# A decoder's first cross attention: query projection by seven block products, and two halves of two groups

**Profile.** How to read it: one execution, slowest core, us unless ns; L and a number is a source line. 1 busy time by engine, 2 the same in 40 slices (tenths; PEclk the granted TensorE clock), 3 DMA queues, 4 the chain that set the end, 5 groups by cost and what they waited for, 6 DMA issues and landing times.

```text
span 3580.8 us, 43559 instructions
## 1 busy us (share of the span) xinstructions
PE 3460.8 (97%) x15948; PEld 2313.5 (65%) x15976; DVE 2088.7 (58%) x3587; ACT 1136.6 (32%) x2075; POOL 1147.8 (32%) x1188
## 2 busy tenths in 40 slices
PE   7999999999999999988999889999999999999997
PEld 5665667766776677666888766665665565555554
DVE  6784444444444444455777878744454336888875
ACT  3443322222222222222111134424343334444430
POOL 4555343434344443433233345510011101121211
PEclk9999999999999999999999999999999999999999
DMA  5001000000000000000000200011010000111101
GB/s 187 30 1 42 1 30 1 30 1 30 1 30 30 1 30 1 13 16 1 24 13 24 54 26 13 1 50 37 18 37 21 26 18 24 36 47 36 48 18 47
DMA packets 88943, 97.93 MB, mean 27 GB/s; under 512 B 24448, under 2 KB 63744, under 8 KB 88096
## 3 DMA queue, kind: packets, MB, share of 16 engines
q1 hardware_dynamic: 88736, 95.14, 8.7%
HBM read 90.94 MB, written 4.19 MB: 27 GB/s over the span
## 4 chain that ended last, share of the span: by engine, by line
PE 89%; DVE 7%; issue 2%; ACT 1%; POOL 1%; DMA 0%; SPq 0%; DVEq 0%; POOLq 0%; another core or an unknown queue 0%; ACTq 0%
PE pp L1812 37%; PE ou L1969 11%; PE ou L1812 6%; PE sc L1812 5%; PE ou L2093 5%; PE pp L2013 5%; PE ou L2062 5%; PE sc L1895 3%; PE tr L1913 3%; PE ou L1930 2%; PE ou L1948 2%; PE sc L1902 1%; PE sc L1884 1%; DVE small L1703 1%; DVE X L1713 1%
## 5 line engine op out<-in xcount | busy, mean ns | idle before, releaser
L1812 PE MATMUL pp<-HT,W 128*128 128x512 f32 (+1 forms) x3392 | 1096.7, 477 | 21.4 <-DMA W<-hd_v 10.1
L1812 PEld LDWEIGHTS pp<-HT,W 128*128 128x128 f32 x3392 | 544.1, 193 | 474.4 <-issue 459.8
L1081 POOL TENSOR_TENSOR E<-E,small 128x512 f32<-128x512 f32 x256 | 264.6, 1055 | 1073.1 <-DVE small L1487 1073.1
L1053 POOL TENSOR_TENSOR SW<-SW,AUX 128x512 f32<-128x512 f32 x160 | 203.9, 1274 | 381.7 <-ACT SW L1218 381.6
L1217 ACT ACTIVATE SW<-pp 64x512 f32<-64x512 f32 x160 | 95.2, 595 | 656.8 <-PE pp L1812 656.7
L1812 PE MATMUL ou<-W,OT 128*128 128x512 f32 x640 | 285.4, 593 | 0.6 <-ACT OT L1369 0.6
L1223 ACT ACTIVATE E<-E 128x512 f32<-128x512 f32 x256 | 160.2, 629 | 376.6 <-DVE E L1596 375.4
L1536 DVE TENSOR_TENSOR QT<-pp,AUX 128x512 f32<-128x512 f32 x128 | 88.1, 689 | 304.8 <-ACT SW L1218 304.8
L1812 PEld LDWEIGHTS pp<-W,HT 128*128 128x128 f32 x1792 | 234.2, 191 | 16.3 <-issue 15.8
L1812 PE MATMUL pp<-W,HT 128*128 128x128 f32 (+1 forms) x1792 | 237.8, 290 | 0.0
L1594 DVE TENSOR_REDUCE small<-sc 128x8 f32<-128x512 f32 (+1 forms) x256 | 175.9, 687 | 89.4 <-PE sc L1884 43.7
(11 more groups left out here) (203 smaller groups left out, 5537.9 us busy)
## 6 DMA issues: line engine op xcount, KB each, us to landing
W<-cross_q SPq DMA_DIRECT2D x8, 1024.0 KB, 5.5
W<-cross_o SPq DMA_DIRECT2D x8, 1024.0 KB, 8.5
W<-cross_q SPq DMA_DIRECT2D x8, 768.0 KB, 4.8
W<-cross_o SPq DMA_DIRECT2D x8, 768.0 KB, 7.3
X<-x_tok SPq DMA_DIRECT2D x4, 1024.0 KB, 14.9
HT<-ctx_T SPq DMA_DIRECT2D x4, 1024.0 KB, 15.7
HT<-ctx_T SPq DMA_DIRECT2D x16, 256.0 KB, 5.0
out<-X SPq DMA_DIRECT2D x4, 1024.0 KB, 4.3
```

The source lines that it names most:

```text
L1053: pool.tensor_tensor(sw3, sw3, sinv, ALU.mult).then_inc(s_swsin, 1)
L1081: pool.tensor_tensor(e3, e3, rinv[:, n % 4, 0:blocks].unsqueeze(2).to_broadcast([P, blocks, 512 // blocks]), ALU.mult).then_inc(s_prob, 1)
L1812: ins = pe.matmul(ps, lhsT, rhs, start=i == 0, stop=i == len(pairs) - 1)
```

**Old kernel.**

| | before |
|---|---|
| median of 3 runs, us | 3583.14 (3580.61 to 3583.88) |
| profiled execution, us | 3582.57 |
| its span, us | 3580.8 |
| PE (TensorE matmul) busy | 3460.8 us, 97% |
| DVE (VectorE) busy | 2088.7 us, 58% |
| ACT (ScalarE) busy | 1136.6 us, 32% |
| POOL (GpSimd) busy | 1147.8 us, 32% |
| mean granted TensorE clock | 0.988 |

**Task.**

```python
q = (x @ Wq).reshape(nb, q_len, 32, 128).transpose(0, 2, 1, 3)     # Wq: 512 x 4096
k = (ctx @ Wk).reshape(nb, q_len, 8, 128).transpose(0, 2, 1, 3)    # Wk: 512 x 1024
v = (ctx @ Wv).reshape(nb, q_len, 8, 128).transpose(0, 2, 1, 3)
q = q * cos + rotate_half(q) * sin                                 # cos, sin by position_ids
k = k * cos + rotate_half(k) * sin
k, v = repeat(k, 4, axis=1), repeat(v, 4, axis=1)
scores = where(mask == 0, -1e9, einsum('bhqd,bhkd->bhqk', q, k) / sqrt(128))
y = einsum('bhqk,bhkd->bhqd', softmax(scores), v)
x = layernorm(x + y.transpose(0, 2, 1, 3).reshape(nb, q_len, 4096) @ Wo)
```

**Change tried.** The query projection of a task becomes seven block products of 256 columns (Strassen) in place of four products of 512 columns; three are in the first part, four in the third. Their sums of weights and of inputs are made by GpSimd; VectorE adds the products into the four blocks of q, ScalarE copies the first, and the rope is applied to each finished block. The tasks run in two halves of two groups, so each of the 8 sets of weights is loaded twice, with the output weights loaded apart. The context of a half lies in one half of its buffer, and the sums of inputs in the other. The output D(n-1) comes ahead of the scores B(n+1).

```diff
-PARTS = {CROSS0: [[("q", 0)], [("k", 0)], [("q", 1), ("q", 2), ("q", 3), ("v", 0)]],
+PARTS = {CROSS0: [[("q", 0), ("q", 1), ("q", 2)], [("k", 0)],
+                  [("q", 3), ("q", 4), ("q", 5), ("q", 6), ("v", 0)]],
-STAGES = [(0, HD16, 1), (1, CROSS0, 8), (2, "ffn0", FSETS), (3, HD16, 1), (4, CROSS1, 8), (5, "ffn1", FSETS)]
+STAGES = [(0, HD16, 1), (1, CROSS0, 16), (2, "ffn0", FSETS), (3, HD16, 1), (4, CROSS1, 8), (5, "ffn1", FSETS)]
...
+            elif what == "q":
+                readers = (("act",), ("dve",), ("act", "dve"), ("dve",), ("dve",), ("dve",), ("dve",))[i]
...
+            elif kind == CROSS0:
+                tasks[stage] = [Task(stage=stage, kind=kind, group=2 * half + t, sub=s, wset=wset + 8 * half + s,
+                                     last_set=s == 7, first=(half == 0 and s == 0 and t == 0))
+                                for half in range(2) for s in range(8) for t in range(2)]
...
             self.turn(u)
+            if n:
+                self.output(c[n - 1], list(range(TILES)))
             if n + 1 < len(c):
                 self.scores(c[n + 1].units[0])
             else:
                 self.add("FC")
             if n:
-                self.output(c[n - 1], list(range(TILES)))
                 self.finish_norm()
+            if n == 2:
+                self.turn_norms(0)
...
+        def q_part(c, h):
+
+            return QT[:, 4 * h:4 * h + 4, 2 * c:2 * c + 2, :]
+
+        Q_DONE = {2: (0, 0), 4: (1, 1), 5: (1, 0), 6: (0, 1)}
...
+            def query_weight_sums(wset):
...
+                pool.tensor_tensor(t[0], a21, a22, ALU.add).then_inc(s_qsum, 1)
+                pool.wait_ge(s_qsum, 4 * n + 1)
+                pool.tensor_tensor(t[1], t[0], a11, ALU.subtract).then_inc(s_qsum, 1)
+                pool.tensor_tensor(t[2], a11, a21, ALU.subtract).then_inc(s_qsum, 1)
+                pool.wait_ge(s_qsum, 4 * n + 2)
+                pool.tensor_tensor(t[3], a12, t[1], ALU.subtract).then_inc(s_qsum, 1)
...
+                        if task.kind == CROSS0 and what == "q" and i in (4, 5, 6):
+                            act.wait_ge(by_dve["pp"], u.dve)
+                            act.wait_ge(s_rope, r - 1)
+                            src = q_part(*Q_DONE[i])
+                            sw = SW[:, r % 2, :].rearrange("p (b j s) -> p b j s", b=4, j=2)
+                            act.activation(sw[0:64], src[64:P], ACT.Copy)
+                            act.activation(sw[64:P], src[0:64], ACT.Copy).then_inc(s_qswap, 1)
+                            continue
...
+                        if task.kind == CROSS0 and what == "q" and i == 0:
+                            act.activation(q_part(1, 0), block_of(ps[:, :]), ACT.Copy).then_inc(by_act["pp"], 1)
...
+                        if task.kind == CROSS0 and what == "q" and i != 2:
+                            c21, c12, c22 = q_part(1, 0), q_part(0, 1), q_part(1, 1)
+                            dst, other = {1: (c12, c21), 3: (c22, c12), 4: (c22, c22), 5: (c21, c12), 6: (c12, c12)}[i]
+                            dve.wait_ge(full["pp"], u.n + 1)
...
+                            dve.tensor_tensor(dst, other, block_of(ps[:, :]), ALU.add).then_inc(by_dve["pp"], 1)
+                            if i >= 5:
+                                times_cos(i - 1)
+                            if i == 6:
+                                times_cos(6)
+                            continue
...
+                    if task.kind == CROSS0:
+                        n = task.wset - first_set
+                        a11, a12, a21, a22 = q_blocks(wq)
+                        b11, b12, b21, b22 = x_blocks(task.group)
+                        s, t = q_sums(n), cross_sums(task.group)
+                        pairs = ((a11, b11), (s[1], t[:, 1]), (a12, b21), (s[2], t[:, 2]), (s[0], t[:, 0]),
+                                 (a22, t[:, 3]), (s[3], b22))
...
+                        if what == "q" and task.kind == CROSS0:
...
+                            a, b = pairs[i]
+                            fresh = i not in (2, 5, 6)
+                            for j in range(2):
+                                for c in range(2):
+                                    ins = pe.matmul(ps[:, j * 256:(j + 1) * 256], a[:, c, j * P:(j + 1) * P], b[:, c, :],
+                                                    start=fresh and j == 0 and c == 0, stop=True, skip_group_check=True)
```

More of the change, by code:

```diff
@@ L196, in project @@
             rope = None
-            if task.kind == CROSS0 and what != "v":
+            if task.kind == CROSS0 and (what == "k" or what == "q" and i in (2, 4, 5, 6)):
                 rope = self.ropes
@@ L716, in w1_blocks, with q_sums, q_blocks, cross_sums @@
             return [w1[:, 2 * r:2 * r + 2, c * P:(c + 1) * P] for c in range(2) for r in range(2)]
+        def q_sums(n):
+            if n == 0:
+                return [SUM[:, k] for k in range(4)]
+            flat = (VR[:, 0, 512:1024], VR[:, 1, 512:1024], PT[:, 1, 0:512], PT[:, 1, 512:1024])
+            return [b.rearrange("p (c n) -> p c n", c=2) for b in flat]
+        def q_blocks(wq):
+            return [wq[:, 2 * r:2 * r + 2, c * 256:(c + 1) * 256] for c in range(2) for r in range(2)]
+        def cross_sums(group):
+            at = 2 * GT + group % 2 * GT
+            return HT[:, :, at:at + GT].rearrange("p k (c n) -> p k c n", c=2)
+        def q_part(c, h):
+            return QT[:, 4 * h:4 * h + 4, 2 * c:2 * c + 2, :]
+        Q_DONE = {2: (0, 0), 4: (1, 1), 5: (1, 0), 6: (0, 1)}
         def held_of(group):
-            buf = VB[:, group, :] if group < 2 else VR[:, group - 2, 512:1024]
+            buf = VB[:, group % 2, :]
             return buf.rearrange("p (i n) -> p i n", i=2)
@@ L786, in decoder_kernel @@
         s_osw = sem("output_weight_sums_ready")
+        s_wo = [sem("output_weights_even_loaded"), sem("output_weights_odd_loaded")]
+        s_qsum = sem("query_weight_sums_ready")
+        s_xbs = sem("cross_input_block_sums_ready")
+        s_qswap = sem("query_block_halves_swapped")
+        s_qcos = sem("query_block_times_cos")
         s_held = sem("held_sum_added")
@@ L813, in set_kind @@
                 if w < sets:
-                    return stage, kind, w % 4 if kind == CROSS1 else w
+                    return stage, kind, w % 4 if kind == CROSS1 else w % 8 if kind == CROSS0 else w
                 w -= sets
@@ L822, in decoder_kernel @@
             _, kind, sub = set_kind(w)
-            parts = 2 + (sub < 3) + (sub % 2 == 0) if kind == CROSS1 else 2 if kind == "ffn0" else 4 if w else 6
+            parts = (2 + (sub < 3) + (sub % 2 == 0) if kind == CROSS1 else 2 if kind == "ffn0"
+                     else 3 if kind == CROSS0 else 4 if w else 6)
             dma_count[w % 2] += 16 * parts
             loaded[w] = dma_count[w % 2]
+        cross0_sets = [w for w in range(n_sets) if set_kind(w)[1] == CROSS0]
+        first_set = cross0_sets[0]
+        hd_tasks = [t for t in cross_tasks if t.stage == 0]
         stage3 = [t for t in cross_tasks if t.stage == 3]
@@ L834, in blocked, with half_table, block_of @@
             return ap.rearrange("p (g k) -> p g k", g=n)
+        def half_table(table, group, h):
+            at = group * GT + h * 256
+            return blocked(table[:, at:at + 256], 4).unsqueeze(2).to_broadcast([P, 4, 2, SEQ])
+        def block_of(ps):
+            return ps.rearrange("p (j b s) -> p b j s", j=2, b=4)
         def read(eng, ring, *uses):
@@ L878, in _, with load_set @@
                 sp.dma_start(dst, consts[name]).then_inc(s_const, 16)
-            def load_set(w):
+            def load_set(w, output=False):
                 stage, kind, sub = set_kind(w)
@@ L895, in load_set @@
                     width, head = 512, P
+                    s_o = s_wo[w % 2]
+                    if output:
+                        sp.dma_start(o, do[sub * width:(sub + 1) * width, :].rearrange("(j p) n -> p j n", p=P)).then_inc(s_o, 16)
+                        return
                 else:
@@ L907, in load_set @@
                 sp.dma_start(v, dv[:, sub * head:(sub + 1) * head].rearrange("(c p) n -> p c n", p=P)).then_inc(s, 16)
-                sp.dma_start(o, do[sub * width:(sub + 1) * width, :].rearrange("(j p) n -> p j n", p=P)).then_inc(s, 16)
+                if kind != CROSS0:
+                    sp.dma_start(o, do[sub * width:(sub + 1) * width, :].rearrange("(j p) n -> p j n", p=P)).then_inc(s, 16)
             def load_codes(m):
@@ L961, in _ @@
             for c in range(KC):
[L962 removed]
+                sp.dma_start(HT[:, c, 0:2 * GT], ctx_T[c * P:(c + 1) * P, 0:2 * GT]).then_inc(s_ctx, 16)
             for st in steps:
@@ L968, in _ @@
                     load_set(1)
+                    load_set(1, output=True)
+                if st.kind == "MASK":
+                    sp.wait_ge(full["pp"], hd_tasks[-1].quarters[-1].kv.n + 1)
+                    load_set(2)
```

(148 more changed lines are left out.)

2 lines of the change are left out of this document (1 added, 1 removed).

**Forecast.** TensorE was taken as the limit of the changed stage. Per task -1.95 + 2.2 + 0.4 = +0.65 us; 32 tasks +21 us, plus 4 us, gave 3608 us, range 3572 to 3630.

**Effect.** Slower: a run takes 3.2% more time than it did.

The changed kernel took 3697.26 us (3696.70 to 3698.14, 4 runs) against 3582.14 us (now the median of 4 runs of the kernel before): 1.0321 times the time before, 95% interval 1.0304 to 1.0339. It is 115 us slower, where 26 us slower had been forecast.

The account below looks back on a forecast made before the run.

Parts of the forecast that it names:

- about 62 us that the products were to save: Query projection on TensorE: seven half-width products at 12.14 us replace four at 14.1, saving 1.95 us in each of 32 tasks.
- The forecast's other case, 3521 us without any wait: Changed stage: if TensorE waits for no PSUM bank, the projection's saving prevails at 3521 us; faster overall had chance 0.22.
- its own 4 us for the first stage: First stage: added loads, sums and rope work cost about 4 us there and nothing elsewhere.
- any shorter wait at product 5: Product 5: with any wait shorter than 2.2 us the projection's saving prevails, 3575 us; faster overall had chance 0.22.
- wait 2.2 us for VectorE: Second half of a projection: product 5 could start at 608.34, but VectorE, after four output sums, frees its bank at 610.56.
- wait 0.4 us in every task: First half of a projection: ScalarE copies product 0 after 7.4 us, TensorE reaches product 2 after 7.0 us.
- counted nothing for the added work of GpSimd: Added sums and rope work lie on engines with idle time, so cost nothing beyond about 4 us in the first stage.

**Why the prediction was right in direction and wrong in size.**

**Main cause.** The products of a task are counted from 0 to 6; 2, 5 and 6 add onto the PSUM banks of 0, 3 and 4. The seven block products are shorter than the four wide ones, but they use each PSUM bank sooner, and VectorE and ScalarE read those banks in an order made for longer products. TensorE then waited 72.0 us ahead of the products that need VectorE's adds and 32.2 us ahead of the product that needs ScalarE's copy; all its waits in the stage grew from 7.2 to 115.4 us, against about 62 us that the products were to save. With VectorE's output sums moved behind those adds, GpSimd's weight sums moved away from the masking, and the first output product freed from waiting for the sums, the same seven products took 3590.43 us in place of 3697.26, 1.0020 times the time before. So 107 of the 115 us went with those waits. From the first to the last scores, waits fell from 115.4 to 33.0 us by that, and TensorE's busy time from 1225 to 1203 us: 82 us were the waits themselves, and 22 the lower clock and slower starts behind them.

**The saving.** The forecast had 14.1 us of query products become 12.14: 1.95 us a task. In the kernel with the three moves a task takes 38.6 us, 1.2 less than before: product 2 still waits 0.16 us there by the profile, and the first product behind a wait or another kind of work takes 1.78 to 1.92 us from start to start, not 1.73. About two thirds of the saving is seen. The forecast's other case, 3521 us without any wait, left out its own 4 us for the first stage; and its remark that any shorter wait at product 5 would make the change pay is too strong, as by its own terms that wait had to fall below 1.4 us.

**Product 5.** The forecast let it wait 2.2 us for VectorE, which makes four output sums first. The trace has it: in one task product 4 starts at 809.51 and should end at 811.24 (809.51 + 1.73), product 5 starts at 813.47, 2.23 us later. This step was right in place and in the size of one wait. That the totals agree (32 x 2.2 = 70 us forecast, 72.0 us found) is in part chance, as two of those waits are longer ones of another kind (below). About half of the usual wait looks like GpSimd's doing: the second output sum takes 1.75 us, some 1 us more than its neighbours, while GpSimd finishes the rope of k (809.34 to 810.94). It took 1.75 us before the change too, and no run took this out alone. With the four sums moved behind the adds, and nothing else, the kernel took 3647.43 us, 50 us less; part of the wait came back ahead of the output.

**Product 2.** The forecast let it wait 0.4 us in every task, because ScalarE copies product 0 only behind the exponentials. In every second task that holds nearly (a start at 842.60 against 840.55 + 1.73 = 842.28 us; 0.16 us of wait by the profile). In the others the wait was 1.8 to 1.9 us: GpSimd's sums of output weights ran under VectorE's masking of the scores, which took 1.48 and 1.54 us in place of 0.70, and everything behind it on VectorE and ScalarE came 1.6 us later. The forecast counted nothing for the added work of GpSimd because that engine had idle time; this step failed. The term was 32.2 us, not 13, of which 7.2 are a single wait in the first tasks. With only those sums moved the masking took 0.70 us again, the waits of product 2 came to 11.4 us, and the kernel took 3682.04 us, 15 us less. The Trainium skill, in "SBUF — State Buffer", section "Who interferes with whom", states that a VectorE instruction with two SBUF inputs contends with a GpSimd instruction that reads SBUF. The trace agrees: the masking reads a mask and a value from SBUF and takes 0.8 us more under GpSimd's sums of 1.27 us, while VectorE's next subtraction (795.20 us), with one input in PSUM and one in SBUF, takes its usual 0.69 us under the same sums.

**The clock.** The forecast put it at nothing without a reason, and this was its largest miss. Before, the granted clock in the stage was 1.00; in the changed kernel 0.97, which over 1340 us is 40 us of TensorE's full speed (0.03 x 1340). About half of these 40 us lie in the first four tasks and in the three where the halves meet, which were granted 0.90 to 0.93 but for one at 1.00. Of the other, steady tasks, those with one wait of 2.1 us were granted 1.00 except one; of the twelve that also had a wait of 1.4 to 1.8 us ahead of product 2, nine were granted 0.96. In one of these the stretch behind a wait of 1.8 and one of 2.1 us was granted 0.66, that is, partly 1.2 GHz instead of 2.4, and a product took 3.66 us instead of 1.99. With only VectorE's sums moved, no wait of a steady task was longer than 1.8 us, and all of these tasks were granted 1.00. TensorE's busy time in the stage rose from 1215 to 1225 us, although it had about 62 us less to do in projections and 12 us more of output in that stretch: 59 us too much, the clock and the slower starts together. In the changed kernel with only the scores put back ahead of the output, TensorE waited 52 us more, the clock was 0.90, and TensorE was busy 91 us longer with no more matmuls. The Trainium skill, in "TensorE: Matmul & The Clock Gate", section "A second HAM failure mode: psum-queue depth-cycling", tells of a kernel whose short idles between groups of matmuls made the clock swing between its two levels. The trace agrees: in the task above the granted clock went from 1.00 to 0.66 and back to 1.00, and no single wait in such tasks was longer than 2.1 us by the profile.

**The halves.** The forecast had nothing for the layer norms of the first two groups, which now come in mid-stage on VectorE, ahead of the adds: TensorE waited 6.63 and 6.64 us there, and those tasks took 48 to 51 us. No run took this part out alone, so its price is argued from the trace. The kernel with the three moves still had tasks of 44.5, 50.4 and 45.7 us at this place, 25 us more than three of its usual ones; these and the first tasks are where it loses what the other tasks gain.

**The sum.** From first to last scores: -62 (saving) + 72 + 32 + 11 - 7 (waits) + 59 (clock and starts, by difference) + 12 (one output that now lies inside the stretch) = 117 us. This is an account and not a test, as waits and busy time must add up to the stretch and the 59 us are what is left over. Ahead of the stretch 4 us came on, as forecast, and behind it 8 went, as that output no longer lies there. Of the costs the forecast had 70 and 13 us of waits and the 4 us, and none of the rest; the clock, at about 40 us, was the largest term that it lacked.

**What to carry to other kernels.**

A shorter product on TensorE can tighten the waits for its PSUM banks, as here: before a wide product is cut into blocks that add onto one bank, lay out what the reading engines have queued ahead of each read, and move that work behind the read. An engine with idle time can still slow another: look for which of its added instructions will run under the other engine's critical ones. When waits of some microseconds come back in every task, price the clock too, from a stretch of the trace at the lower level.

**What was not expected of the hardware.**

The granted clock fell although no wait in a steady task was longer than 2.1 us: nine of the twelve tasks with a wait of 1.4 to 1.8 us and one of 2.1 were granted 0.96, and with waits of 2.3 to 3.2 and of 2.1 us in the tasks the stage was granted 0.90. From 0.97 to 0.90 TensorE was busy 91 us longer. A masking copy into PSUM on VectorE went from 0.70 to 1.5 us while GpSimd added blocks of weights in SBUF, and went back to 0.70 us when those additions were moved away.
